# Global attention: the row of maxima copied by VectorE instead of ScalarE; W transforms with four buffers and two queues; results stored in parts; semaphore clears on five engines

**Profile.** The page is one execution under the profiler, slowest core; times in us unless marked ns, Lnnn a source line. Parts: engine busy times, 40 slices in busy tenths (PEclk is TensorE's granted clock), DMA queues, the critical chain, the costliest instruction groups (busy, mean ns, idle before and its releaser), DMA issues. The chain is left out here.

```text
span 5584.7 us, 145469 instructions
## 1 busy us (share of the span) xinstructions
PE 4677.5 (84%) x49125; PEld 3030.6 (54%) x49125; DVE 3887.4 (70%) x7259; ACT 3819.2 (68%) x5887; POOL 2429.7 (44%) x3046
## 2 busy tenths in 40 slices
PE   6669888996764657887967699999999999999997
PEld 4356665663531435665644355555555555555555
DVE  5569886663113547883436688888888888888883
ACT  5469884441222758885725399888989899989893
POOL 4322223330001433333316366666666666666664
PEclk9789998997676878998978799999999999999999
DMA  4455542114336345652226600101010101010105
GB/s 139 144 115 127 116 90 66 56 57 131 80 88 172 125 129 124 140 108 86 84 86 220 177 0 13 26 7 32 1 38 1 39 1 38 1 39 1 38 1 192
DMA packets 561336, 436.68 MB, mean 78 GB/s; under 512 B 225947, under 2 KB 541469, under 8 KB 548893
## 3 DMA queue, kind: packets, MB, share of 16 engines
q1 hardware_dynamic: 561053, 432.94, 29.9%
HBM read 273.11 MB, written 159.74 MB: 78 GB/s over the span
## 5 line engine op out<-in xcount | busy, mean ns | idle before, releaser
L594 POOL TENSOR_TENSOR ga_p_lo<-ga_p,ga_p_hi 128x512 f16<-128x512 f32 x1281 | 1462.5, 1158 | 877.1 <-DVE ga_p_lo L764 822.2
L749 DVE TENSOR_REDUCE ga_part_max<-ga_mx 128x1 f32<-128x512 f32 x2096 | 1367.6, 686 | 198.7 <-PE ga_mx L610 194.8
L705 ACT ACTIVATE ga_p<-ga_st 128x1024 f32<-128x1024 f32 x1027 | 1051.0, 1023 | 245.1 <-PE ga_st L628 194.7
L708 ACT ACTIVATE ga_p_hi<-ga_st 128x1024 f16<-128x1024 f32 x1026 | 1045.8, 1019 | 0.4
L646 PEld LDWEIGHTS ga_o_ps<-ga_v,ga_p_hi 128*128 128x128 f16 x8192 | 755.7, 96 | 294.8 <-issue 156.6
L646 PE MATMUL ga_o_ps<-ga_v,ga_p_hi 128*128 128x65 f16 x8192 | 862.4, 193 | 28.5 <-DVE ga_p_lo L764 27.3
L648 PE MATMUL ga_o_ps<-ga_v,ga_p_hi 128*128 128x64 f16 x8192 | 861.7, 195 | 2.3 <-issue 2.3
L650 PE MATMUL ga_o_ps<-ga_v,ga_p_lo 128*128 128x65 f16 x8192 | 856.8, 192 | 4.6 <-issue 4.6
L610 PE MATMUL ga_mx<-ga_k_hh,ga_q_hl 128*128 128x512 f16 x2096 | 805.5, 385 | 61.9 <-DVE ga_part_max L749 36.2
L626 PE MATMUL ga_st<-ga_q_hl,ga_k_hh 128*128 (+1 forms) x2054 | 782.4, 381 | 11.9 <-issue 10.9
L648 PEld LDWEIGHTS ga_o_ps<-ga_v,ga_p_hi 128*128 128x128 f16 x8192 | 760.6, 97 | 44.3 <-issue 4.3
(11 more groups left out here) (237 smaller groups left out, 8854.9 us busy)
## 6 DMA issues: line engine op xcount, KB each, us to landing
l_q<-qk_local SPq DMA_DIRECT2D x136, 256.0 KB, 5.5
l_k<-qk_local SPq DMA_DIRECT2D x136, 256.0 KB, 7.3
qk_local<-f_qks SPq DMA_DIRECT2D x128, 256.0 KB, 2.8
v_local<-f_vs SPq DMA_DIRECT2D x32, 520.0 KB, 3.1
att_local<-l_o SPq DMA_DIRECT2D x32, 512.0 KB, 5.2
t_a<-att_local SPq DMA_DIRECT2D x32, 512.0 KB
x<-t_y SPq DMA_DIRECT2D x128, 128.0 KB
f_x<-x SPq DMA_DIRECT2D x32, 512.0 KB, 3.9
```

The lines of the kernel that those rows point to most:

```text
L594: pool.tensor_tensor(p_lo[kp % RING][:, h, :], p32[kp % RING][:, h, :], p_hi[kp % RING][:, h, :], ALU.subtract).then_inc(low_pool, 1)
L705: act.activation(p32[kp % RING][:, :, :], st[kp % ST][:, :, :], ACT.Exp, scale=exp_scale)
L708: act.activation(p_hi[kp % RING][:, :, :], st[kp % ST][:, :, :], ACT.Exp, scale=exp_scale).then_inc(exp_done, 1)
L749: dve.tensor_reduce(part_max[:, k // KC, part:part + 1], mx[x][:, :], AX.X, ALU.max).then_inc(mx_read, 1)
```

**Timings so far.**

| | before |
|---|---|
| median of 3 runs | 5574.29 us (5573.16 to 5577.85) |
| the profiled execution: its time, its span | 5586.52 us, 5584.7 us |
| global attention, first row copy to last (L713) | 3182.8 to 5460.4 us of the span |
| busy in 3180 to 5460 us: PE, DVE, ACT, POOL | 2174.01, 1973.53, 2030.63, 1453.43 us |
| semaphore clears (L59), all on SyncE's queue | 325 |
| last store of global attention issued, first load of the next phase issued | 5473.57, 5481.02 us |

**Task.**

```python
# layer 1, Fourier mixer: the transforms along W are the two "W transforms"
xf = jnp.fft.rfft2(x.astype(jnp.float32), axes=(1, 2), norm='ortho')
...
out = jnp.fft.irfft2(full, s=(H, W), axes=(1, 2), norm='ortho').astype(x.dtype)
return out + bias

# layer 3, global attention (2 images x 4 heads, 4096 x 4096 scores each, hd = 64)
atten = jnp.einsum('bihd,bjhd->bijh', q, k) * scale
atten = jax.nn.softmax(atten, axis=2)
res = jnp.einsum('bijh,bjhd->bihd', atten, v)
```

**Patch.** The copy of `row_ps` into `q_hm` goes from ScalarE (step 12) to VectorE (step 9); VectorE now does its `low` between the two reductions of a step instead of after them. The head's result is stored in four parts (global attention) or two (local attention). The W transforms have four buffers instead of two, load x ahead of the matrix, and issue their stores from ScalarE. The semaphore clears at a phase's end are dealt out to five engines.

```diff
@@ Phase.__exit__
-        for sem in self.used:
-            self.nc.sync.sem_clear(sem)
+        nc = self.nc
+        engines = (nc.sync, nc.scalar, nc.vector, nc.tensor, nc.gpsimd)
+        for k, sem in enumerate(self.used):
+            engines[k % len(engines)].sem_clear(sem)
@@ global_attention_phase
-    COL_STEP, ROW_STEP, COPY_STEP = 7, 8, 12
+    COL_STEP, ROW_STEP, COPY_STEP = 7, 8, 9
...
+    STORES = 4
...
-                sp.wait_ge(block_out, QB * (n + 1) + FREE)
-                sp.dma_start(out[b * S:(b + 1) * S, h * hd:(h + 1) * hd].rearrange("(t p) f -> p t f", p=P),
-                             o_head[u][:, :, :]).then_inc(head_stored[u], 16)
+                img = out[b * S:(b + 1) * S, h * hd:(h + 1) * hd].rearrange("(t p) f -> p t f", p=P)
+                for part in range(STORES):
+                    tiles = slice(part * S // P // STORES, (part + 1) * S // P // STORES)
+                    sp.wait_ge(block_out, QB * n + (part + 1) * QB // STORES + FREE)
+                    sp.dma_start(img[:, tiles, :], o_head[u][:, tiles, :]).then_inc(head_stored[u], 16)
@@ scalar
-            def rows_to_q(mj, u, q0):
-                act.wait_ge(rows_ready, mj + 1)
-                act.activation(q_hm[u][hd:P, bass.ds(q0, GT)], row_ps[hd:P, :], ACT.Copy).then_inc(q_ready, 1)
...
-                    if kp == COPY_STEP:
-                        rows_to_q(j + 1, u_next, q_next)
@@ vector
+            def rows_to_q(mj, u, q0):
+                dve.wait_ge(rows_ready, mj + 1)
+                dve.tensor_copy(q_hm[u][hd:P, bass.ds(q0, GT)], row_ps[hd:P, :]).then_inc(q_ready, 1)
...
-                    for x in range(2):
-                        reduce_half((j + n) * UNITS, k, x)
+                    reduce_half((j + n) * UNITS, k, 0)
                     if kp + 1 < KP:
                         low(j, kp + 1)
                     else:
                         low(j + 1, 0)
+                    reduce_half((j + n) * UNITS, k, 1)
+                    if kp == COPY_STEP:
+                        rows_to_q(j + 1, u_next, q_next)
                     if kp == COL_STEP:
                         max_to_cols(j + 1, steps)
@@ local attention
+    STORES = 2
...
+                img = out[n // heads, :, :, n % heads * hd:(n % heads + 1) * hd].rearrange("t p f -> p t f")
+                for part in range(STORES):
+                    patches = slice(part * PATCHES // STORES, (part + 1) * PATCHES // STORES)
+                    sp.wait_ge(out_ready, n * QUADS // 2 + (part + 1) * QUADS // 2 // STORES + TWO)
+                    sp.dma_start(img[:, patches, :], o_head[u][:, patches, :]).then_inc(head_stored[u], 16)
@@ w_transform_phase
+    RING = 4
...
-        x_in = [ph.sb(f"x{u}", [P, FEW, C]) for u in range(2)]
-        r_in = [ph.sb(f"r{u}", [P, FEW, C]) for u in range(2)]
-        y = [ph.sb(f"y{u}", [P, FEW, C]) for u in range(2)]
-        pr = [ph.ps(f"p{k}", [P, 512]) for k in range(4)]
+        x_in = [ph.sb(f"x{u}", [P, FEW, C]) for u in range(RING)]
+        r_in = [ph.sb(f"r{u}", [P, FEW, C]) for u in range(RING)]
+        y = [ph.sb(f"y{u}", [P, FEW, C]) for u in range(RING)]
+        pr = [ph.ps(f"p{k}", [P, 512]) for k in range(2 * RING)]
...
+            load(0, 0)
+            sp.dma_start(m[:, :], matrix).then_inc(m_loaded, 16)
+            for u in range(1, RING):
+                load(0, u)
+            with sp.Fori(0, STEPS // RING - 1) as i:
+                for u in range(RING):
+                    sp.wait_ge(copied, 2 * (RING * i + u) + 2)
+                    load(i + 1, u)
+
+        @block.scalar
+        def _(act):
             def store(i, u):
-                sp.wait_ge(copied, 2 * (2 * i + u) + 2)
+                act.wait_ge(copied, 2 * (RING * i + u) + 2)
...
-            with sp.Fori(0, STEPS // 2 - 1) as i:
-                for u in range(2):
+            with act.Fori(0, STEPS // RING) as i:
+                for u in range(RING):
                     store(i, u)
-                    load(i + 1, u)
```

More of the change, by code:

```diff
@@ L577, in _ @@
             for u in range(2):
-                sp.wait_ge(head_stored[u], 16 * (HEADS // 2) + FREE)
+                sp.wait_ge(head_stored[u], 16 * STORES * (HEADS // 2) + FREE)
         def blocks_of(eng):
@@ L709, in high @@
                                scale=exp_scale).then_inc(exp_done, 1)
-            def rows_to_q(mj, u, q0):
-                act.wait_ge(rows_ready, mj + 1)
-                act.activation(q_hm[u][hd:P, bass.ds(q0, GT)], row_ps[hd:P, :], ACT.Copy).then_inc(q_ready, 1)
-            def attend(j, u_next, q_next):
+            for kp in range(LEAD):
+                whole(0, kp)
+                high(kp)
+            whole(0, LEAD)
+            for j in blocks_of(act):
                 for kp in range(LEAD, KP + LEAD):
                     high(kp)
-                    if kp == COPY_STEP:
-                        rows_to_q(j + 1, u_next, q_next)
                     whole(j * KP, kp + 1)
@@ L725, in attend @@
                                ACT.Copy).then_inc(sums_out, 1)
[L727 to L732, removed]
-                for u in range(2):
-                    with act.Fori(0, QB - 1) as qb:
-                        attend(a * (2 * QB) + u * QB + qb, u, (qb + 1) * GT)
-                    attend(a * (2 * QB) + u * QB + QB - 1, 1 - u, 0)
         @block.vector
@@ L765, in low, with attend @@
                                       ALU.subtract).then_inc(low_dve, 1)
-            def attend(a, j, u, qb):
+            def attend(a, j, u, qb, u_next, q_next):
                 steps = Chain(dve, dve_steps, 2 + OWN * j)
@@ L781, in attend @@
                 den = rden[:, :].rearrange("p (t o) -> p t o", o=1).broadcast_to([P, QT, hd])
-                dve.wait_ge(head_stored[u], 16 * a + FREE)
+                dve.wait_ge(head_stored[u], 16 * STORES * a + FREE)
                 dve.tensor_tensor(o_head[u][:, bass.ds(qb * QT, QT), :], o_sum[:, :, 0:hd], den,
@@ L800, in _ @@
             max_to_cols(0, Chain(dve, dve_steps, 0))
+            rows_to_q(0, 0, 0)
             for k in range(EARLY):
@@ L807, in _ @@
                     with dve.Fori(0, QB - 1) as qb:
-                        attend(a, a * (2 * QB) + u * QB + qb, u, qb)
-                    attend(a, a * (2 * QB) + u * QB + QB - 1, u, QB - 1)
+                        attend(a, a * (2 * QB) + u * QB + qb, u, qb, u, (qb + 1) * GT)
+                    attend(a, a * (2 * QB) + u * QB + QB - 1, u, QB - 1, 1 - u, 0)
 PATCHES = (H // PR) * (W // PC)
@@ L962, in _ @@
                 u = n % 2
-                sp.wait_ge(out_ready, (n + 1) * QUADS // 2 + TWO)
-                sp.dma_start(out[n // heads, :, :, n % heads * hd:(n % heads + 1) * hd].rearrange("t p f -> p t f"),
-                             o_head[u][:, :, :]).then_inc(head_stored[u], 16)
+                img = out[n // heads, :, :, n % heads * hd:(n % heads + 1) * hd].rearrange("t p f -> p t f")
[3 more added lines that the diff above has]
+                    sp.dma_start(img[:, patches, :], o_head[u][:, patches, :]).then_inc(head_stored[u], 16)
                 if n + 2 <= B * heads:
@@ L969, in _ @@
             for u in range(2):
-                sp.wait_ge(head_stored[u], 16 * (B * heads // 2) + FREE)
+                sp.wait_ge(head_stored[u], 16 * STORES * (B * heads // 2) + FREE)
         def bodies(eng):
@@ L1118, in normalise @@
                 if t == 0:
-                    pool.wait_ge(head_stored[u], 16 * pair + FREE)
+                    pool.wait_ge(head_stored[u], 16 * STORES * pair + FREE)
                 den = rden[x][:, :].rearrange("p (t o) -> p t o", o=1).broadcast_to([P, 4, hd])
@@ L2117, in w_transform_phase @@
     STEPS = H // FEW
+    RING = 4
     with Phase(nc, name) as ph:
         m = ph.sb("m", [P, P])
-        x_in = [ph.sb(f"x{u}", [P, FEW, C]) for u in range(2)]
-        r_in = [ph.sb(f"r{u}", [P, FEW, C]) for u in range(2)]
-        y = [ph.sb(f"y{u}", [P, FEW, C]) for u in range(2)]
-        pr = [ph.ps(f"p{k}", [P, 512]) for k in range(4)]
+        x_in = [ph.sb(f"x{u}", [P, FEW, C]) for u in range(RING)]
+        r_in = [ph.sb(f"r{u}", [P, FEW, C]) for u in range(RING)]
+        y = [ph.sb(f"y{u}", [P, FEW, C]) for u in range(RING)]
+        pr = [ph.ps(f"p{k}", [P, 512]) for k in range(2 * RING)]
         m_loaded = ph.sem("m_loaded")
-        loaded = ph.sems("loaded", 2)
+        loaded = ph.sems("loaded", RING)
         done = ph.sem("done")
         copied = ph.sem("copied")
-        stored = ph.sems("stored", 2)
+        stored = ph.sems("stored", RING)
         block = ph.block()
@@ L2133, in lines @@
         def lines(ap, i, u, b):
-            return ap.rearrange("b (s n) w c -> b s w n c", n=FEW)[b:b + 1, bass.ds(2 * i + u, 1)].rearrange("b s w n c -> (b s w) n c")
+            return ap.rearrange("b (s n) w c -> b s w n c", n=FEW)[b:b + 1, bass.ds(RING * i + u, 1)].rearrange("b s w n c -> (b s w) n c")
         def packed(ap, i, u):
```

(30 more changed lines are left out.)

**Outcome.** The edit saved 2.4% of the run time.

The kernel with the change took 5440.1 us (median of 4 runs, 5431.84 to 5444.9), against 5573.73 us for the kernel before on the same chip. The ratio is 0.9759, 95% interval 0.9742 to 0.9776: 134 us less, where 56 us less were forecast, and outside the forecast's range of 5485 to 5550 us.

The account below looks back on a forecast made before the run. Global attention was taken as bound by the hand-over of `p_lo` between GpSimd and VectorE, 1.97 us per ordinary step, unchanged. Savings 33 + 16 + 7 = 56 us gave 5518 us, between 5485 and 5550, with 0.91 for faster.

Parts of the forecast that it names:

- Global attention, forecast 0: The 64 blocks of global attention: no net change, give or take 0.3 us each, or 20 us.
- VectorE's two bursts per block: Global attention: columns of maxima and division stretch GpSimd's wait to about 2.16 us, 1.35 us more per block; left unchanged.
- The copy of the row of maxima: Global attention: ScalarE loses 0.59 us per block that the chain did not await; VectorE takes it in idle time; 0.
- The feared cost of the second reduction's later end: Global attention: TensorE's matmul waits for that buffer; with the copy 1 us per block, 5582 us; slower given 0.04.
- The W transforms, forecast 33: Both W transforms: four buffers and stores on another queue save 37 us, from 80 to 55 and 110 to 98; 33 taken.
- a share of 0.9: W transforms: DMA engines' expected busy share with the change, up from 0.62 of 80 us and 0.80 of 110 us.
- Clears, forecast 16: Phase ends: 325 semaphore clears take 22 us, about 4 over five engines; 16 us less.
- Results stored in parts, forecast 7: Ends of attention stages: quarter-size last store saves perhaps 4 us in global attention, halves 3 us in both local attentions.

**Why the prediction came out less than half of the gain.**

The direction was right and the size was not: 56 us less were forecast, 134 us less measured in the median (142 in the two profiled executions). The main cause of the measured gain has two halves of nearly the same size, 65 us in global attention, where the prediction put the blocks at zero, and 66 us in the W transforms, which it put at 33. Of the 65 us, 3.8 lie at the stage's end and belong to the clears and the stores; 61 are the blocks.

**Global attention, forecast 0, measured 65 us less: the step that failed.** The prediction said that the change leaves VectorE's two bursts per block (the columns of maxima, the division) as they are, because two reductions still lie between two of VectorE's shares of `p_lo`. It counted the instructions between the shares and took their durations from the trace as fixed. They were not: the column operation's 1.14 us for 4 elements per partition was mostly standing still until GpSimd's running instruction was done. The same instruction takes 0.18 us at the start of the stage, when GpSimd does not run, and in all 64 blocks it ends 0.02 to 0.05 us after GpSimd's instruction. In the old order it followed VectorE's share directly, and the end of that share is just what starts GpSimd's next 1.16 us. The new order puts one reduction of 512 elements per partition, which takes 0.68 us here and 0.69 us where GpSimd does not run, into that time, and the column operation takes 0.41 us. The product of the division fell from a mean of 1.23 us to 0.61 us; the last one of the stage, without GpSimd, takes 0.43 us, and the others end 0.27 to 0.29 us after GpSimd's instruction, however long they take. GpSimd's wait behind each of the two bursts fell from about 2.16 to 1.56 us. The two instructions lost 1.3 us per block, and the blocks became 0.97 to 1.24 us shorter, since VectorE lies in the chain of `p_lo` there.

The runs show this directly. With the order of VectorE's work alone changed in the old kernel, the stage fell from 2336.4 to 2264.2 us and the kernel took 5506.79 us against 5577.57. With the order alone put back in the new kernel, the stage took 2338.0 us and the kernel 5502.03 us. With only the column operation moved behind one more reduction, and the order otherwise old, it fell from 1.14 to 0.42 us, the division's product stayed at 1.23 us, and the kernel took 5538.57 us against 5577.57, that is 39 us less. That last run excludes, for the column operation, the reading by which an earlier end of VectorE's share of `p_lo` brought the gain. For the division no run separates the two readings; there the cause is read from where its product ends.

The Trainium skill, page "SBUF — State Buffer", section "Who interferes with whom", says that VectorE and GpSimd share one pair of ports as an exclusive lock, that a `tensor_scalar` in a two-port mode, or a `tensor_tensor` with both inputs in SBUF beside a GpSimd instruction that reads SBUF, is blocked until a GpSimd instruction that began first ends, and that `tensor_reduce` does not contend on trn2. This trace agrees in what it can show: the `tensor_scalar` ends 0.02 to 0.05 us after GpSimd's instruction in both kernels, and the small reduction from SBUF just ahead of it takes 0.19 us in the new kernel while GpSimd is running, as at the start of the stage, where it is not. Which port or mode an instruction used, no row shows.

**The copy of the row of maxima: right inside a block.** The prediction said that ScalarE loses 0.59 us that nothing waited for, and that VectorE has idle time for it around the step in which it makes no share of `p_lo`, so that both come to nothing. The copy takes 0.69 us on VectorE. With the new order, blocks take 34.17 and 33.95 us with the copy on ScalarE, and 34.23 and 33.96 us with it on VectorE. The stage was still 7 us shorter with the copy on ScalarE, although the store of the result in one piece and the clears on SyncE alone cost it 3.8 us at its end. The difference lies mostly in the blocks between pairs of heads, 38.1 to 39.6 us there and 41.9 to 42.4 us in the new kernel. Why these are longer was not isolated and stays open; with the old global attention the same blocks took 39.2 to 43.1 us from run to run, so a part of it may be chance. The feared cost of the second reduction's later end did not appear.

**The W transforms, forecast 33, measured 66 us less: the mechanism was right, the term too small.** The prediction named the trip load, matmul, copy, load with two buffers. Four buffers and still one queue brought the two stages from 87.1 and 118.7 to 58.9 and 89.4 us; two buffers and a second queue brought them to 88.1 and 107.3 us; both together to 57.1 and 82.4 us. What failed is the way to the number. That the windows were narrower than the stages, 80 and 110 us, mattered little: over the whole stages the same working gives 27 + 12 = 39 us. The step that failed is the next one: the share of busy DMA time was taken as an amount of work that is kept, to be run at a share of 0.9. In the first transform that amount was indeed kept (0.62 x 87.1 = 54.0 us, then 0.95 x 57.1 = 54.2 us), and only the 0.9 was too low. In the second it fell, 0.81 x 118.7 = 96.1 us before and 0.98 x 82.4 = 80.8 us after, for the same bytes. The rate would have been the better guide: it rose from 194 and 213 to 295 and 306 GB/s over the whole stages, and in the middle of the second transform of the new kernel it was 357 GB/s over 55 us and 372 GB/s over 40 us:

```profile
1625.00:1680.00 55.00, 31.91 (x53) 10.20 (x52) 17.66 (x26) 0.00 (x0) 0.00 (x0) 0.84 1.07 357
...
1630.00:1670.00 40.00, 23.09 (x37) 7.45 (x38) 12.44 (x18) 0.00 (x0) 0.00 (x0) 0.82 1.07 372
```

The Trainium skill, page "SBUF — State Buffer", section "A bandwidth-pool intuition that's wrong (but worth ruling out)", gives about 358 GB/s between HBM and one core. The trace does not bear this out as a limit: the 357 GB/s of the first window come close to it, and the 372 GB/s of the second, in a program on one core, lie above it. An estimate from that page's figure, for the 213 GB/s x 118.7 us = 25.3 MB of the second transform, is 71 us, with the fill and the drain to be added; the stage took 82.4 us.

**Clears, forecast 16, measured 11 us less.** The phase ends fell from 22.7 to 12.0 us together. The prediction took 0.067 us from clear to clear on SyncE, which makes 22 us, divided by five, and counted 16 of the 18 us between. Both ends of this were off. From a phase's first clear to its last, the stretches sum to 19.1 us before, the clears starting 0.058 us apart on SyncE, and to 8.5 us after, not 4: the engines do not clear at the same pace, and the barrier comes behind the slowest. At the end of the first phase, before and then after (count, shortest, median and longest in ns, first and last start in us; PEldq is TensorE's queue):

```profile
L59 SPq EVENT_SEMAPHORE_RANGE_CLEAR  x35: 25/29/39, 239.0 to 240.9; - x35
```

```profile
L61 SPq EVENT_SEMAPHORE_RANGE_CLEAR  x7: 25/29/39, 238.3 to 238.7; - x7
L61 PEldq EVENT_SEMAPHORE_RANGE_CLEAR  x7: 56/56/58, 238.4 to 239.1; - x7
```

TensorE's seven start 0.117 us apart, twice SyncE's distance. The rest of the 13 phase ends, 3.6 us together, stayed as it was.

**Results stored in parts, forecast 7, measured about 9 us less.** From the last store of global attention to the next phase's first load it was 7.45 us and is 3.61 us, 3.8 less. But 1.0 us of that are the clears at this phase's end (1.87 us before, 0.84 after), so the stores gave 2.8 us, where 4 were forecast. The two local attentions lost 4.5 and 3.8 us, of which 0.8 and 0.9 us are the clears; the rest, 6.6 us, was forecast at 3. No run isolated this, and the 7x7 stage alone varies by 3.6 us from run to run with the same code (585.4 to 589.0 us), so for it the size is not shown.

**What to carry to other kernels.**

A duration in a trace can hold a wait: when a tiny VectorE instruction takes about as long as the GpSimd instruction beside it and ends with it, price it by the same instruction where GpSimd is idle, and ask which work without that contention could be put ahead of it. Count what starts at the end of each instruction, not only how many instructions lie between two points of a chain. For a stage limited by the trip through its buffers, work out the new time from the bytes and a rate that a trace has shown, not from the busy share of the DMA engines, which is not a fixed amount of work.

**What the runs showed of the hardware that was not expected.**

- A VectorE `tensor_scalar` of 128x4 elements took 0.18 us with GpSimd idle. Beside GpSimd's 1.16 us instruction it took 0.41 us behind one reduction and 1.14 us right behind the hand-over, and ended 0.02 to 0.05 us after that instruction both times.
- A clear of a semaphore starts 0.058 us after the one ahead of it on SyncE's queue and 0.117 us after it on TensorE's, so clears dealt evenly over five engines took 8.5 us where SyncE alone took 19.1 us.
- The share of busy DMA engines can be over 1: 1.07 in the middle of the second W transform at 357 GB/s, against 0.86 at 227 GB/s before. Per GB/s the share fell by a fifth (0.86 / 227 = 0.0038, 1.07 / 357 = 0.0030). In windows of 10 us in that transform of the new kernel it stayed at 1.07 to 1.08 while the rate was between 267 and 392 GB/s.
- The granted TensorE clock, a mean of stretches at its two levels of 1.2 and 2.4 GHz, was higher where TensorE waited less: it rose from 0.66 to 0.86 of full speed over the first W transform and from 0.66 to 0.75 over the second, and TensorE's busy time for the same 64 matmuls fell from 51.09 to 35.40 us in the first.
